# The last FFN's second row block sums in a bank of its own; last addition and store by row blocks

## The chip, the cores and the metric

One Trainium2 chip. The kernel runs as one program on all eight cores; each core computes two of the 16 sequences and nothing is exchanged. The metric is the device time of the slowest core in microseconds (us). Median before: 276.47 us.

## What is computed

Sixteen sequences of 256 rows and 256 columns pass through four residual layers: attention, an FFN, an RWKV-style block, and the same FFN again. Only the last matters here:

```python
def _L0_ffn_ref(x, w_gate, w_up, w_down):
    gate = jnp.einsum('bsd,hd->bsh', x, w_gate)
    up = jnp.einsum('bsd,hd->bsh', x, w_up)
    gated = jax.nn.silu(gate) * up
    return jnp.einsum('bsh,dh->bsd', gated, w_down)
...
x = x + _L0_ffn_ref(_layernorm(x, axis=-1), w_gate, w_up, w_down)
return x
```

The hidden width is 1024. The result is float32.

## The kernel before

A core holds its two sequences in `x`, 128 partitions by four row blocks of 256 columns (two blocks of 128 rows per sequence, `NB = 2`). The kernel calls the FFN four times, `n = 0` to `3`: the first layer's two sequences, then the last layer's two. The call `n = 3` is the last work of the program.

Every product is made of three matmuls (`products`, L205), since each float32 factor is split into a rounded part (`_hi`) and a rest (`_lo`): hi x hi, lo x hi, hi x lo.

One FFN call runs over eight blocks of 128 hidden units, `NF = 8`. For block `t`, the stage `up.n.t` puts gate and up into one of two PSUM banks (12 matmuls); ScalarE applies silu (L888); VectorE multiplies by up (`h_gate`, L1124); ScalarE rounds (L893) and VectorE or GpSimd makes the rest (`h_rest`, L493). Then `down.n.d` (`f_down`) multiplies the block's 256 rows with 128 rows of the down weights. Row block `b = 0` is first, three matmuls, then `b = 1`, three more. Both sum over all eight blocks in one PSUM bank, `ACC` (bank 5): row block 0 in its first 256 columns, row block 1 in its last 256. The last matmul of a stage raises the semaphore `down`. When `down` shows that all eight stages are done, VectorE adds the bank to `x` in one instruction of 512 columns (`f_add`, L1128) and raises `f_added`. SyncE waits for `f_added` and stores the sequence's 256 rows with one DMA of 256 KB (L551). At the end it waits until both stores have landed.

The order of work on TensorE, ScalarE, GpSimd and VectorE is written out by hand in four tables. TensorE's ends with `up.3.7 down.3.4 down.3.5 down.3.6 down.3.7`, VectorE's with `fadd.3`. Each engine runs its list in order and waits on semaphores.

The list `R` has five PSUM banks, bank 6, banks 2 to 4 and bank 7, which are handed out in turn to the uses in `BANK_USES`. There are 27 uses, the last being `fturn.3`. `take_bank` makes TensorE wait for `release` of the use that had the bank five uses earlier.

Of the kernel before, what the change touches and what calls it, by code (L numbers as in the profile page):

```python
# [23 lines left out]
ALU = mybir.AluOpType  # L24
# [4 lines left out]
P = 128  # L29
NSEQ_ALL, SEQ, HID = 16, 256, 256  # L30
NSEQ = NSEQ_ALL // CORES
NB = SEQ // P
# [7 lines left out]
NF = FF // P  # L40
# [50 lines left out]
def stages_of(text):  # L91
# [99 lines left out]
BANK_USES = [stage for stage in TENSOR_ORDER if stage[0] in ("fturn", "rturn", "proj", "rout", "key", "cr", "val") and  # L191
             (stage[0] != "val" or stage[2] == 0) and stage[:2] != ("fturn", 0)]


def after(eng, semaphore, count):

    if count > 0:
        eng.wait_ge(semaphore, count)


def products(pe, out, lhs, rhs, first, last):

    passes = ((0, 0), (0, 1), (1, 0))
    for n, (a, b) in enumerate(passes):
        mm = pe.matmul(out, lhs[a], rhs[b], start=first and n == 0, stop=last and n == 2, skip_group_check=True)  # L205
    return mm


def kernel_program(nc, x_in, w_group, w_out, rope_in, ident_in, bf_in, w_ffn, w_rwkv, cols_in, out):
    ctx = ExitStack()  # L210

    def sb(name, shape, dt=F32, c=ctx):
        return c.enter_context(nc.sbuf_tensor(name, shape, dt))

    def sem(name):
        return ctx.enter_context(nc.semaphore(name))
# [8 lines left out]
    with ctx:  # L225

        x = sb("x", [P, NSEQ * NB, HID])
# [14 lines left out]
        f_hs = [sb(f"f_h_{p}", [P, 2, SEQ], F32R) for p in ("hi", "lo")]  # L242
# [25 lines left out]
        with ExitStack() as mem:  # L268
# [14 lines left out]
        G, ACC, R = banks[0:2], banks[5], [banks[6], *banks[2:5], banks[7]]  # L283


        x_loaded = [sem(f"x_loaded{s}") for s in range(NSEQ)]
        const_loaded, cols_loaded, stored = sem("const_loaded"), sem("cols_loaded"), sem("stored")
        wg_loaded = [[sem(f"wg_loaded{b}{k}") for k in range(NK)] for b in range(WG_BUFS)]
# [18 lines left out]
        gate_up, silu, h_made, h_hi, down, f_added = (  # L307
            sem(n) for n in ("gate_up", "silu", "h_made", "h_hi", "down", "f_added"))
# [4 lines left out]
        def split(kind, n, part=0):  # L313

            for semaphore, order in zip(lo_parts[kind], (VECTOR_ORDER, SCALAR_ORDER if kind == "wgsum" else GPSIMD_ORDER)):
                pieces = [stage for stage in order if stage[0] == kind]
                if (kind, n, part) in pieces:
                    return semaphore, STEPS.get(kind, 1) * (pieces.index((kind, n, part)) + 1)
# [16 lines left out]
        def release(stage):  # L335

            kind, n, q = stage
            if kind == "fturn":
                return x_split, n + 1
            if kind == "proj":  # L340
                return rs[n][("floored", "tanh", "o_made")[q]], (1, NK, NK)[q]
            name, count = {"rturn": ("hT_ready", NK * (q + 1)), "rout": ("y_added", 1), "key": ("s_made", q + 1), "cr": ("tanh", NK + 1),
                           "val": ("u_made", 1)}[kind]
            return rs[n][name], count

        def rows(s, b, n=1):
            return x[:, s * NB + b:s * NB + b + n, :].rearrange("p o c -> p (o c)")
# [9 lines left out]
        def down_of(d):  # L357
            return [p[:, DOWN0 + d // 4, d % 4 * HID:(d % 4 + 1) * HID] for p in fw]
# [23 lines left out]
        def tables(eng, w, _):  # L382

            done, count = split("tables", w)
            eng.wait_ge(scaled, 1)
            g = gain[:, w:w + 1, :].broadcast_to([P, NB, D])
            b = bias[:, w:w + 1, :].broadcast_to([P, NB, D])
            m = m1[:, 2 * w, 0:NB * D].rearrange("p (b d) -> p b d", b=NB)
            eng.tensor_tensor(tabA[:, w, :, :], cos[:, :, :], g, ALU.mult).then_inc(done, 1)
            eng.tensor_tensor(tabB[:, w, :, :], sin[:, :, :], g, ALU.mult).then_inc(done, 1)  # L390
            eng.tensor_tensor(tabC[:, w, :, :], cos[:, :, :], b, ALU.mult).then_inc(done, 1)
            eng.tensor_tensor(m, sin[:, :, :], b, ALU.mult).then_inc(done, 1)
            eng.wait_ge(done, count - 1)
            for part in range(2):
                lo, hi = part * D // 2, (1 - part) * D // 2
                c = tabC[:, w, :, lo:lo + D // 2]
                i_ = eng.tensor_tensor(c, c, m[:, :, hi:hi + D // 2], ALU.add)
            i_.then_inc(done, 1)
# [53 lines left out]
        def wo_rest(eng, g, _):  # L452
            eng.wait_ge(wo_hi, g + 1)
            eng.tensor_tensor(wo_value(wo[1], g), wo_value(wo_raw, g), wo_value(wo[0], g).bitcast(F32),
                              ALU.subtract).then_inc(split("wolo", g)[0], 1)

        def fw_rest(eng, n, _):
            eng.wait_ge(fw_hi, n + 1)
            eng.tensor_tensor(fw[1][:, n, :], fw_raw[:, n, :], fw[0][:, n, :].bitcast(F32),
                              ALU.subtract).then_inc(split("fwlo", n)[0], 1)  # L460
# [49 lines left out]
        with nc.Block() as block:  # L510
            @block.sync
            def _(sp):
                xv = x_in.rearrange("s (b p) c -> p (s b) c", p=P)

                def load_x(s):
                    sp.dma_start(x[:, s * NB:(s + 1) * NB, :], xv[:, s * NB:(s + 1) * NB, :]).then_inc(x_loaded[s], 16)

                def load_wg(g):
                    if g >= WG_BUFS:
                        sp.wait_ge(qkv_ready, U * (LAST_OF[g - WG_BUFS] + 1))  # L520
                    for k in range(NK):
                        sp.dma_start(wg_raw[:, g % WG_BUFS, k, :], w_group[k, g]).then_inc(wg_loaded[g % WG_BUFS][k], 16)  # L522

                def load_wo(g):
                    if g >= WO_BUFS:
                        sp.wait_ge(o_projected, LAST_OF[g - WO_BUFS] + 1)
                    sp.dma_start(wo_raw[:, g % WO_BUFS, :, :], w_out[:, g * REP:(g + 1) * REP, :]).then_inc(wo_loaded[g % WO_BUFS], 16)

                load_x(0)
                sp.dma_start(ident[:, :], ident_in).then_inc(ident_loaded, 16)  # L530
                load_wg(0)
                load_x(1)
                load_wg(1)
                sp.dma_start(rope[:, :, :, :], rope_in).then_inc(const_loaded, 16)
                sp.dma_start(low[:, :, :], bf_in).then_inc(const_loaded, 16)
                load_wo(0)
                load_wg(2)
                load_wo(1)
                sp.dma_start(cols[:, :, :], cols_in).then_inc(cols_loaded, 16)
                for n in range(NFW):  # L540
                    sp.dma_start(fw_raw[:, n, :], w_ffn[:, n, :]).then_inc(fw_loaded[n], 16)
                load_wg(3)
                load_wo(2)
                load_wo(3)

                sp.wait_ge(turned["turnq"], U * NT)
                for n in range(NRW):
                    sp.dma_start(rw_raw[:, n, 0:RW_WIDTH[n]], w_rwkv[:, n, 0:RW_WIDTH[n]]).then_inc(rw_loaded[n], 16)
                for s in range(NSEQ):
                    sp.wait_ge(f_added, NSEQ + s + 1)  # L550
                    sp.dma_start(out[s].rearrange("(b p) c -> p b c", p=P), x[:, s * NB:(s + 1) * NB, :]).then_inc(stored, 16)  # L551
                sp.wait_ge(stored, NSEQ * 16)

            @block.tensor
            def _(pe):
# [147 lines left out]
                def f_down(n, d):  # L703
                    if d == 0:
                        if n == 0:
                            pe.wait_ge(s_exp, U * NT)
                        after(pe, f_added, n)
                    if n == 0 and d % 4 == 0:
                        pe.wait_ge(*split("fwlo", DOWN0 + d // 4))
                    pe.wait_ge(*split("hlo", n, d))  # L710
                    for b in range(NB):
                        mm = products(pe, ACC[:, b * HID:(b + 1) * HID], [p[:, d % 2, b * P:(b + 1) * P] for p in f_hs],
                                      down_of(d), d == 0 and b == 0, d == NF - 1)
                    mm.then_inc(down, 1)

                def r_turn(s, c):
                    turn(yh[s], take_bank("rturn", s, c), rs[s]["normed"], c).then_inc(rs[s]["turned"], 1)
# [282 lines left out]
            def _(dve):  # L1000
# [123 lines left out]
                    dve.tensor_tensor(h, h, G[t % 2][:, SEQ:2 * SEQ], ALU.mult).then_inc(h_made, 1)  # L1124

                def f_add(n, _):
                    dve.wait_ge(down, NF * (n + 1))
                    dve.tensor_tensor(rows(n % 2, 0, NB), ACC[:, :], rows(n % 2, 0, NB), ALU.add).then_inc(f_added, 1)  # L1128

# [164 lines left out]
```

## Time and profile before

| what | us |
|---|---|
| three timed runs | 277.83, 276.37, 276.47 |
| the profiled execution, its own time | 276.86 |
| its span, from the first instruction to the last, slowest core (core 2) | 274.5 |
| spans of the eight cores | 272.6 to 274.5 |
| TensorE busy in the span | 258.7 (94%) |
| VectorE, ScalarE, GpSimd busy | 219.1, 185.0, 99.7 |

The rows further down are of core 2; times are counted from its first instruction. A matmul's duration there is longer than the distance to the next one, since matmuls are pipelined. SPq is SyncE's own sequence: an issue there is the time that SyncE is held by it, and landing is counted from its start.

### The profile page before, as it was taken

The page shows a single profiled execution, that of the slowest core. Times are in us where ns is not written, and L with a number is a line of the kernel's source. Part 1 is how long each engine was busy: PE and PEld are TensorE (multiplying, and loading weights), DVE is VectorE, ACT ScalarE, POOL GpSimd, SP SyncE. Part 2 cuts the span into 40 slices and gives each one's busy share as a digit, 9 for nine tenths or more (in the row PEclk, how much of TensorE's full clock was granted, in tenths as well). Part 3 has the DMA queues.
Part 4 walks back from the last instruction along what each step waited for, and adds up shares of the span by engine and source line. Part 5 has one row for each costly group of instructions (what it writes and reads, how often), then busy time and mean ns, then how long its engine had stood idle before and what let it go on. Part 6 is the DMA issues. An engine that isn't in the chain of part 4 may idle for free.

```text
span 274.5 us, 5530 instructions; the slowest of 8 cores (272.6 to 274.5 us)
## 1 busy us (share of the span) xinstructions
PE 258.7 (94%) x1918; PEld 233.2 (85%) x1921; DVE 219.1 (80%) x471; ACT 185.0 (67%) x609; POOL 99.7 (36%) x112
## 2 busy tenths in 40 slices
PE   6787899999999999999999999999889999999993
PEld 2355677889799898999989999999678999999993
DVE  1899899998998999999976697889998865474422
ACT  1568999999779789777788964277458534434341
POOL 2124567898643775417940022120220311110020
PEclk9799999999999999999999999999999999999999
DMA  5999230000002000020195000000000000000101
GB/s 163 317 274 298 81 115 0 4 0 4 0 4 78 0 2 1 8 70 0 47 292 165 0 2 0 0 2 0 2 1 4 0 0 2 0 2 0 41 0 38
DMA packets 5290, 13.85 MB, mean 50 GB/s; under 512 B 656, under 2 KB 1936, under 8 KB 5264
## 3 DMA queue, kind: packets, MB, share of 16 engines
q1 hardware_dynamic: 5264, 13.51, 16.4%
q8 instruction: 15, 0.25, 0.4%
q14 instruction: 11, 0.09, 0.1%
HBM read 12.99 MB, written 0.52 MB: 49 GB/s over the span
## 4 chain that ended last, share of the span: by engine, by line
PE 64%; ACT 12%; DVE 6%; DMA 5%; issue 4%; POOL 4%; SPq 3%; ACTq 0%; DVEq 0%; POOLq 0%
PE bank L205 56%; DMA fw_raw<-w_ffn 5%; PE bank L617 3%; ACT sq L828 3%; ACT qn L849 2%; PE bank L644 2%; ACT probs L874 2%; PE bank L575 1%; ACT fw_hi L808 1%; SPq L522 1%; POOL m L428 1%; ACT qT_hi L817 1%; POOL m L414 1%; POOL ve L969 1%; DVE mixf L1157 1%
## 5 line engine op out<-in xcount | busy, mean ns | idle before, releaser
L205 PE MATMUL bank<-xT_hi,fw_hi 128*128 128x256 f32 x128 | 36.4, 285 | 0.0
L205 PE MATMUL bank<-xT_lo,fw_hi 128*128 128x256 f32 x128 | 35.9, 281 | 0.0
L205 PE MATMUL bank<-xT_hi,fw_lo 128*128 128x256 f32 x128 | 35.9, 280 | 0.0
L874 ACT ACTIVATE probs<-bank,negmax 128x128 f32<-128x128 f32 (+1 forms) x64 | 27.3, 474 | 1.7 <-DVE negmax L1077 1.1
L888 ACT ACTIVATE f_h<-bank 128x256 f32<-128x256 f32 x32 | 12.3, 384 | 23.7 <-PE bank L205 16.5
L849 ACT ACTIVATE qn<-bank,rstd 128x128 f32<-128x128 f32 x80 | 24.2, 415 | 3.1 <-POOL rstd L971 3.0
L971 POOL TENSOR_TENSOR rstd<-ve,half 128x4 f32<-128x4 f32 (+1 forms) x24 | 25.1, 1046 | 1.9
L205 PE MATMUL bank<-wg_hi,xT_hi 128*128 128x512 f32 (+1 forms) x64 | 23.3, 364 | 2.6 <-ACT qn L849 1.5
L1124 DVE TENSOR_TENSOR f_h<-f_h,bank 128x256 f32<-128x256 f32 x32 | 13.4, 418 | 15.0 <-ACT f_h L888 14.7
L828 ACT ACTIVATE sq<-bank 128x128 bf16<-128x128 f32 x80 | 22.3, 338 | 3.3 <-PE bank L205 3.3
L205 PEld LDWEIGHTS bank<-xT_hi,fw_hi 128*128 128x128 f32 x128 | 24.1, 189 | 0.4 <-DVE xT_lo L1118 0.3
L205 PEld LDWEIGHTS bank<-xT_lo,fw_hi 128*128 128x128 f32 x128 | 24.1, 188 | 0.0
L205 PEld LDWEIGHTS bank<-xT_hi,fw_lo 128*128 128x128 f32 x128 | 24.2, 189 | 0.0
L893 ACT CAST f_h_hi<-f_h 128x256 fp32r<-128x256 f32 x32 | 12.9, 404 | 13.7 <-PE bank L205 11.7
L205 PE MATMUL bank<-wg_hi,xT_lo 128*128 128x512 f32 (+1 forms) x64 | 21.6, 338 | 0.0
L205 PE MATMUL bank<-wg_lo,xT_hi 128*128 128x512 f32 (+1 forms) x64 | 21.6, 337 | 0.0
L205 PE MATMUL bank<-qT_hi 128*128 128x128 f32 (+1 forms) x64 | 20.2, 316 | 0.0
L780 PE MATMUL bank<-idle 128*128 128x512 bf16 x62 | 18.7, 453 | 1.5 <-POOL deps L988 1.3
L969 POOL TENSOR_TENSOR ve<-ssum,deps 128x4 f32<-128x4 f32 (+1 forms) x24 | 8.6, 359 | 30.2 <-ACT sq L828 30.2
L828 ACT ACTIVATION_READ_ACCUMULATOR sq<-bank 128x1 f32 x80 | 19.4, 269 | 0.0
L205 PE MATMUL bank<-fw_hi,f_h_hi 128*128 128x256 f32 x64 | 18.2, 285 | 0.3 <-DVE f_h_lo L493 0.3
L205 PE MATMUL bank<-wo_hi,oT_hi 128*128 128x256 f32 x64 | 18.3, 286 | 0.0
(172 smaller groups left out, 955.6 us busy)
## 6 DMA issues: line engine op xcount, KB each, us to landing
wg_raw<-w_group SPq DMA_DIRECT2D x8, 384.0 KB, 7.3
fw_raw<-w_ffn SPq DMA_DIRECT2D x6, 512.0 KB, 16.0
rw_raw<-w_rwkv SPq DMA_DIRECT2D x6, 512.0 KB, 7.5
wo_raw<-w_out SPq DMA_DIRECT2D x4, 512.0 KB, 7.1
x<-x_in SPq DMA_DIRECT2D x2, 256.0 KB, 5.2
rope<-rope_in SPq DMA_DIRECT2D x1, 512.0 KB, 8.2
out<-x SPq DMA_DIRECT2D x2, 256.0 KB, 2.7
rw_raw<-w_rwkv SPq DMA_DIRECT2D x1, 256.0 KB, 11.2
```

The costliest lines, as they stand in the source:

```text
L205: mm = pe.matmul(out, lhs[a], rhs[b], start=first and n == 0, stop=last and n == 2, skip_group_check=True)
L617: return pe.matmul(o, src, ident[:, :], start=clear, stop=False, is_transpose=True, skip_group_check=True)
L644: mm = pe.transpose(bank[:, h * P:(h + 1) * P], src, ident[:, :])
L780: pe.matmul(G[0][:, :] if tail else W[:, :], idle[:, 0:P], idle[:, :], start=True, stop=True, skip_group_check=True)
L828: a = act.activation(sq[:, u, h * D:(h + 1) * D], bank[:, at:at + D], ACT.Square, accum_out=ssum[:, u, h:h + 1])
L849: a = act.activation(qn[:, u, h * D:(h + 1) * D], bank[:, at:at + D], ACT.Copy, scale=rstd[:, u, h:h + 1])
L874: a = act.activation(probs[:, u, h * keys:(h + 1) * keys], bank[:, h * keys:(h + 1) * keys], ACT.Exp, bias=negmax[:, r:r + 1], accum_out=r ...
L888: act.activation(f_h[:, t % 2, :], G[t % 2][:, 0:SEQ], ACT.Silu).then_inc(silu, 1)
L893: act.copy(f_hs[0][:, d % 2, :], f_h[:, d % 2, :]).then_inc(h_hi, 1)
L969: pool.tensor_tensor(ve[:, u, 0:n], ssum[:, u, 0:n], deps[:, 0:n], ALU.add).then_inc(var_ready, 1)
L971: pool.tensor_tensor(rstd[:, u, 0:n], ve[:, u, 0:n], half[:, 0:n], ALU.pow).then_inc(rstd_ready, 1)
L1124: dve.tensor_tensor(h, h, G[t % 2][:, SEQ:2 * SEQ], ALU.mult).then_inc(h_made, 1)
```

## The change

In the last FFN call alone (`LAST_FFN = 3`), row block 0 sums in the first half of bank 5 as before, and row block 1 in the first half of the bank of `R` that the next use would get: 27 modulo 5 is 2, which is bank 3. `down.3.0` waits for the release of that bank's last use (`fturn.2`, so `x_split` at 3). In `down.3.7` the last matmul of each row block raises a new semaphore, `last_down`. The last `f_add` becomes two additions of 256 columns, one per row block, each of which waits for its count of `last_down` and raises `f_added`. The store of the second sequence becomes two stores of 128 KB. The order of the stages in the four tables is the same.

```diff
+        LAST_FFN = 2 * NSEQ - 1
+        LAST_ACC = [ACC[:, 0:HID], R[len(BANK_USES) % len(R)][:, 0:HID]]
+        last_down = sem("last_down")
...
-                for s in range(NSEQ):
-                    sp.wait_ge(f_added, NSEQ + s + 1)
-                    sp.dma_start(out[s].rearrange("(b p) c -> p b c", p=P), x[:, s * NB:(s + 1) * NB, :]).then_inc(stored, 16)
-                sp.wait_ge(stored, NSEQ * 16)
+                sp.wait_ge(f_added, NSEQ + 1)
+                sp.dma_start(out[0].rearrange("(b p) c -> p b c", p=P), x[:, 0:NB, :]).then_inc(stored, 16)
+                for b in range(NB):
+                    sp.wait_ge(f_added, NSEQ + b + 2)
+                    sp.dma_start(out[1, b * P:(b + 1) * P, :], x[:, NB + b, :]).then_inc(stored, 16)
+                sp.wait_ge(stored, (1 + NB) * 16)
...
                     pe.wait_ge(*split("hlo", n, d))
+                    if n == LAST_FFN and d == 0:
+                        pe.wait_ge(*release(BANK_USES[-len(R)]))
                     for b in range(NB):
-                        mm = products(pe, ACC[:, b * HID:(b + 1) * HID], [p[:, d % 2, b * P:(b + 1) * P] for p in f_hs],
-                                      down_of(d), d == 0 and b == 0, d == NF - 1)
-                    mm.then_inc(down, 1)
+                        o = LAST_ACC[b] if n == LAST_FFN else ACC[:, b * HID:(b + 1) * HID]
+                        mm = products(pe, o, [p[:, d % 2, b * P:(b + 1) * P] for p in f_hs],
+                                      down_of(d), d == 0 and (b == 0 or n == LAST_FFN), d == NF - 1)
+                        if n == LAST_FFN and d == NF - 1:
+                            mm.then_inc(last_down, 1)
+                    if n < LAST_FFN or d < NF - 1:
+                        mm.then_inc(down, 1)
...
                 def f_add(n, _):
+                    if n == LAST_FFN:
+                        for b in range(NB):
+                            dve.wait_ge(last_down, b + 1)
+                            dve.tensor_tensor(rows(n % 2, b), LAST_ACC[b], rows(n % 2, b), ALU.add).then_inc(f_added, 1)
+                        return
                     dve.wait_ge(down, NF * (n + 1))
```

TensorE's last stage, `down.3.7`, before (`fw` is the down weight, `f_h` the hidden block; the bank is the target):

```order
L205 MATMUL bank5<-fw_hi,f_h_hi 128x256 [waits hlo_vector]
L205 MATMUL bank5<-fw_lo,f_h_hi 128x256
L205 MATMUL bank5<-fw_hi,f_h_lo 128x256
L205 MATMUL bank5<-fw_hi,f_h_hi 128x256
L205 MATMUL bank5<-fw_lo,f_h_hi 128x256
L205 MATMUL bank5<-fw_hi,f_h_lo 128x256
```

The same stage now:

```order
L205 MATMUL bank5<-fw_hi,f_h_hi 128x256 [waits hlo_vector]
L205 MATMUL bank5<-fw_lo,f_h_hi 128x256
L205 MATMUL bank5<-fw_hi,f_h_lo 128x256
L205 MATMUL bank3<-fw_hi,f_h_hi 128x256
L205 MATMUL bank3<-fw_lo,f_h_hi 128x256
L205 MATMUL bank3<-fw_hi,f_h_lo 128x256
```

Nothing moved; the three matmuls of row block 1 have another target, and TensorE has 1768 rows in both programs.

VectorE's end, from the gate products of the last hidden blocks to the last addition, before:

```order
L1124 TENSOR_TENSOR f_h<-f_h,bank1 128x256 [waits silu]
L1124 TENSOR_TENSOR f_h<-f_h,bank0 128x256 [waits silu]
L1124 TENSOR_TENSOR f_h<-f_h,bank1 128x256 [waits silu]
L493 TENSOR_TENSOR f_h_lo<-f_h,f_h_hi 128x256 [waits h_hi] x2
L1128 TENSOR_TENSOR x<-bank5,x 128x512 [waits down]
```

And now:

```order
L1135 TENSOR_TENSOR f_h<-f_h,bank1 128x256 [waits silu]
L1135 TENSOR_TENSOR f_h<-f_h,bank0 128x256 [waits silu]
L1135 TENSOR_TENSOR f_h<-f_h,bank1 128x256 [waits silu]
L496 TENSOR_TENSOR f_h_lo<-f_h,f_h_hi 128x256 [waits h_hi] x2
L1141 TENSOR_TENSOR x<-bank5,x 128x256 [waits last_down]
L1141 TENSOR_TENSOR x<-bank3,x 128x256 [waits last_down]
```

One addition of 512 columns has become two of 256, each with a wait of its own.

SyncE's end, from the loads of the RWKV weights on, before:

```order
L548 DMA rw_raw<-w_rwkv 128x1024 [waits turnq_turned]
L548 DMA rw_raw<-w_rwkv 128x1024 x5
L548 DMA rw_raw<-w_rwkv 128x512
L551 DMA out<-x 128x2x256 [waits f_added] x2
L510 UNCONDITIONAL_BRANCH [waits stored]
```

And now:

```order
L551 DMA rw_raw<-w_rwkv 128x1024 [waits turnq_turned]
L551 DMA rw_raw<-w_rwkv 128x1024 x5
L551 DMA rw_raw<-w_rwkv 128x512
L553 DMA out<-x 128x2x256 [waits f_added]
L556 DMA out<-x 128x256 [waits f_added] x2
L513 UNCONDITIONAL_BRANCH [waits stored]
```

The second of two whole stores has become two of half its size, each behind its own wait.

## Rows read from the trace of the kernel before

**Rows 1.** End of the chain that ended last: start us, us, what.

```profile
268.98 1.73 PE bank L205 x12
...
270.73 0.69 DVE x L1128
```

**Rows 2.** Timeline, TensorE, `down.3.7`: start us, us, engine, line, op, out<-in, shape.

```profile
269.79 0.29 PE L205 MATMUL bank<-fw_hi,f_h_hi 128*128 128x256 f32 x1
269.92 0.29 PE L205 MATMUL bank<-fw_lo,f_h_hi 128*128 128x256 f32 x1
270.04 0.30 PE L205 MATMUL bank<-fw_hi,f_h_lo 128*128 128x256 f32 x1
270.18 0.28 PE L205 MATMUL bank<-fw_hi,f_h_hi 128*128 128x256 f32 x1
270.30 0.28 PE L205 MATMUL bank<-fw_lo,f_h_hi 128*128 128x256 f32 x1
270.41 0.28 PE L205 MATMUL bank<-fw_hi,f_h_lo 128*128 128x256 f32 x1
```

**Rows 3.** Timeline behind it, VectorE and SyncE; in brackets idle before, and releaser.

```profile
270.73 0.69 DVE L1128 TENSOR_TENSOR x<-bank,x 128x512 f32<-128x512 f32 x1 [1.09 <-PE bank L205]
271.45 0.40 SPq L551 DMA_DIRECT2D out<-x  x1
```

**Rows 4.** The two stores to `out`, and what SyncE waited for last (us, times, longest).

```profile
DMA to landing us min/median/max: 2.6/2.7/2.7
...
SPq L510 <- DMA out<-x: 2.3, 1, 2.3
```

**Rows 5.** Windows behind the last issue; last columns: granted clock, DMA share, GB/s.

```profile
272.15:272.40 0.25, 0.00 (x0) 0.00 (x0) 0.00 (x0) 0.00 (x0) 0.00 (x0) 1.00 0.08 29
272.40:272.65 0.25, 0.00 (x0) 0.00 (x0) 0.00 (x0) 0.00 (x0) 0.00 (x0) 1.00 1.00 348
272.65:272.90 0.25, 0.00 (x0) 0.00 (x0) 0.00 (x0) 0.00 (x0) 0.00 (x0) 1.00 0.99 340
272.90:273.15 0.25, 0.00 (x0) 0.00 (x0) 0.00 (x0) 0.00 (x0) 0.00 (x0) 1.00 0.93 316
273.15:273.40 0.25, 0.00 (x0) 0.00 (x0) 0.00 (x0) 0.00 (x0) 0.00 (x0) 1.00 0.06 17
```

**Rows 6.** Page, costliest groups: the gate product; busy us, mean ns, idle before.

```profile
L1124 DVE TENSOR_TENSOR f_h<-f_h,bank 128x256 f32<-128x256 f32 x32 | 13.4, 418 | 15.0 <-ACT f_h L888 14.7
```

**Rows 7.** Timeline: two VectorE instructions in a row, and the addition of FFN call 2.

```profile
255.58 0.42 DVE L1124 TENSOR_TENSOR f_h<-f_h,bank 128x256 f32<-128x256 f32 x1 [1.31 <-ACT f_h L888]
255.91 0.42 DVE L493 TENSOR_TENSOR f_h_lo<-f_h,f_h_hi 128x256 fp32r<-128x256 f32 x1
...
256.99 0.28 PE L205 MATMUL bank<-fw_hi,f_h_lo 128*128 128x256 f32 x1
257.10 0.28 PE L205 MATMUL bank<-xT_hi,fw_hi 128*128 128x256 f32 x1
...
257.30 0.69 DVE L1128 TENSOR_TENSOR x<-bank,x 128x512 f32<-128x512 f32 x1 [0.97 <-PE bank L205]
```

**Rows 8.** Timeline, TensorE, from an up stage to `down.3.0` and on to the next up.

```profile
258.41 0.28 PE L205 MATMUL bank<-xT_hi,fw_lo 128*128 128x256 f32 x1
258.53 0.28 PE L205 MATMUL bank<-fw_hi,f_h_hi 128*128 128x256 f32 x1
...
259.12 0.29 PE L205 MATMUL bank<-fw_hi,f_h_lo 128*128 128x256 f32 x1
259.25 0.28 PE L205 MATMUL bank<-xT_hi,fw_hi 128*128 128x256 f32 x1
```

**Rows 9.** The seven loads of L548 (ns min/median/max, starts), and ten us of window.

```profile
L548 SPq DMA_DIRECT2D rw_raw<-w_rwkv x7: 328/433/481, 134.9 to 137.7; - x7
...
138.00:148.00 10.00, 9.45 (x72) 8.54 (x71) 7.44 (x20) 9.63 (x21) 3.10 (x2) 1.00 0.96 279
```

**Rows 10.** The splittings of the turned x (L1118): ns min/median/max, first and last start.

```profile
L1118 DVE TENSOR_TENSOR xT_lo<-bank,xT_hi x4: 678/686/691, 142.4 to 249.8; 128x512 fp32r<-128x512 f32 x4
```

## The prediction

> **What bounds the kernel now.** I read the chain of work that ended last first, and only its end, because the diff touches nothing before the last FFN. Up to 268 us it is TensorE. The last 12 products (the down stages of hidden blocks 6 and 7) take 1.73 us, and behind them stands one addition of 0.69 us [rows 1]. The timeline shows the hand-overs. The last product starts at 270.41 and the addition at 270.73 [rows 2, 3], so the signal arrives 0.32 us after the start of the last product. The addition ends at 271.42 and SyncE issues the store at 271.45, for 0.40 us [rows 3]. Nothing else runs after that. SyncE then sits 2.3 us until the store has landed [rows 4], so it lands at 271.45 + 0.40 + 2.3 = 274.15 and the span ends at 274.5, 0.35 us later.
>
> The windows split those 2.7 us. The DMA engines are idle until about 272.38 and busy for (0.08 + 1.00 + 0.99 + 0.93 + 0.06) x 0.25 = 0.77 us, ending near 273.17 [rows 5]. That is 0.93 us from issue to the first byte, 0.77 to 0.79 of data, and 0.98 from the last byte to the semaphore. Of the last 3.8 us, from the end of the last product (270.69) to the end of the span, the only terms that grow with size are the addition and the 0.77 us of data. Everything else is hand-over.
>
> **The change, part by part.**
>
> *The first row block ends earlier.* In the last down stage the three products of row block 0 come first: they start at 269.79, 269.92 and 270.04, and those of block 1 run from 270.18 to 270.41 [rows 2]. The signal for block 0 now follows the product at 270.04. With the same 0.32 us, its addition starts at 270.36. That a signal comes this fast while TensorE runs on is seen in the FFN before: product at 256.99, addition at 257.30, that is 0.31 us [rows 7], with the next stage's products right behind it.
>
> *Two additions of 256 columns instead of one of 512.* The nearest row for one is the gate product, also one operand from PSUM and 128x256: 418 ns [rows 6]. The first runs from 270.36 to 270.78. The second needs the signal of the last product, unchanged at 270.73, and VectorE. VectorE starts the next instruction of this size 0.33 us after the last one (255.58 and 255.91 [rows 7]), so it is free at 270.69 and the second starts at 270.73 and ends at 271.15. Should it have to wait for the end of the first, it starts at 270.78 and ends at 271.20.
>
> *Two stores of 128 KB instead of one of 256 KB.* The first is issued at 270.78 + 0.03 = 270.81 and holds SyncE to 271.21. The only thing queued behind it on SyncE is the second store's own wait. The sum for the second store is then set by SyncE, not by the addition: seven issues in a row start 2.8 us apart from first to last, 0.47 each, for a median of 0.43 [rows 9], so some 0.04 us lies between two. It goes out at 271.25, since the other reckoning (addition done at 271.15 to 271.20, plus 0.03) comes out earlier. Against 271.45 that is **0.20 us gained**, with 0.18 to 0.27 as the ends (0.27 if only the addition counted).
>
> *Less data behind the last issue.* Half of 0.77 is 0.385 us, **0.38 us gained**. The first half moves from 270.81 + 0.93 = 271.74 to 272.12 and the second from 272.18 to 272.56, so the engines are free when the second comes. It lands at 272.56 + 0.98 = 273.54 instead of 274.15. No row shows a store of half the size, so the bounds are 0 (a store of any size lands in the 2.6 to 2.7 us of the two in the trace [rows 4]) and 0.39. I take the upper end, because the windows show the engines saturated at 340 to 348 GB/s, and so the time going with bytes. The Trainium skill, DMA: Bandwidth & Descriptors, section on the anatomy of one DMA, puts a DMA of the GpSimd path at about 2.0 us plus bytes at 436 GB/s; 131 KB would then be worth 0.30 us, and the whole sum 0.50 instead of 0.58. The windows measured here say 340, and they decide.
>
> *A bank of its own, at nothing.* Number and order of products stay. What is new is that the target bank changes inside each down stage (8 times) and between two down stages in a row (3 times). Such a switch stands in the trace wherever an up stage meets a down stage: 0.12 us from 258.41 to 258.53, and 0.13 from 259.12 to 259.25 [rows 8]; inside one bank the starts are 0.11 to 0.14 apart [rows 2]. So 11 switches cost 0 to 0.11 us; I take 0. The added wait on TensorE, for the release of that bank, is for the third splitting of a turned x out of four; even the fourth starts at 249.8 [rows 10], and the product that waits starts at 258.53. Nothing is queued behind a wait that is already met. The added signal of the fourth product from the end holds nothing: the products of every down stage so far end in one, and the next starts 0.11 to 0.13 us later (256.99 to 257.10 [rows 7], 259.12 to 259.25). The wait of the final barrier counts to 48 instead of 32 and ends with the second store.
>
> *Sum.* 0.20 + 0.38 = 0.58 us off the profiled execution, 276.86 to 276.28 (its span is 274.5; 2.4 us lie around it and stay). The profiled execution stands 0.39 above the median of the runs shown, 276.47, so the median goes to **275.9**. The ends of the terms give 0.18 - 0.11 = 0.07 up to 0.27 + 0.39 = 0.66 us of gain. About 0.5% (1.38 us) is what a measurement can tell from no change, and even the largest sum is half of that: I call it no change that can be measured. The three timed runs, 276.37 to 277.83, are wider apart than the whole effect.
>
> **The rivals.**
>
> *The half store is as slow as the whole one.* Then only the earlier issue counts: 0.20 us, 276.3. For it: 1.9 of the 2.7 us lie outside the stretch in which data moves. Against it speak the saturated windows [rows 5].
>
> *The change does not bring the first block forward.* If the signal of the fourth product from the end is not seen until TensorE has drained, the first addition starts at 270.73, the second 0.33 later at 271.06 and ends at 271.48; its store goes out behind the first one (271.18 + 0.44 = 271.62), 0.17 later than now, and gains 0.38 in data: 0.21 us, 276.3. Against it stand the 0.31 us after the product at 256.99 [rows 7], measured while TensorE ran on.
>
> *Slower: the second store waits for the first.* If its data could not move until the first store is acknowledged, the first would be done at 272.12 + 0.98 = 273.10, and the second at 273.10 + 0.38 + 0.98 = 274.46, that is 0.31 us later than now: 276.8; with its own 0.93 us of start as well, 1.24 later: 277.7. It decides as soon as the first acknowledgement comes after 272.8. Against it: seven loads issued 0.47 us apart kept the engines at a share of 0.96 for 10 us [rows 9], which leaves no gap of that size between one and the next. For it: those were loads, and no two stores overlap in this trace. The Trainium skill, same page, section on queues, rings and completion order, says that a semaphore's increment lands only after every earlier write of that DMA engine, and that data descriptors carry no barrier; by that only the increments queue up, in the order in which the data goes anyway, and this rival falls.
>
> **How the numbers follow.** Forecast (0.4 to 0.66 us of gain) 0.70; half store as slow 0.14; signal not early 0.08; second store waits 0.08. The likeliest is 275.9. The cases reach from 275.8 to 276.8, the dear form of the last to 277.7; the timed and profiled executions, without the highest, lie 0.5 apart, and that is put on the lower side in full and on the upper in part: range 275.2 to 276.9. Faster by over 0.5% (under 275.1) needs twice my largest sum and could only be scatter: 0.04. Slower by over 0.5% (above 277.85) needs the dearest form of the last rival and some scatter: 0.02. The rest, 0.94, is within 0.5%.
>
> **What would show it.** In the profile of the changed kernel: the first addition starts some 0.3 us after the product that is fourth from the end, and before the last product has ended; two additions of about 0.42 us; the last issue 0.84 us after the last product's start (now 1.04); one stretch of DMA of about 0.4 us per store, with the first over when the second begins; from the last issue to landing 2.3 us. The distance from the last product's start to the end of the span, 4.1 us now, is 3.5. The prediction is wrong if the pitch of the products in the last down stages grows, if the second store's data starts only after the first has landed, or if the time moves by more than 1 us with the end unchanged: then it came from somewhere that the diff does not name.

## The result, and the profile after

| | before | after |
|---|---|---|
| median of 21 runs each, us | 277.21 | 275.46 |
| lowest, us | 276.25 | 275.12 |
| the profiled execution, its own time | 276.86 | 276.29 |
| its span, slowest core | 274.5 | 274.5 |
| time outside that span | 2.36 | 1.79 |

The ratio of after to before is 0.9949, with a 95% interval of 0.9934 to 0.9963. That is 1.4 us less, 1.0 to 1.8, where the prediction said 0.58. Two runs of the changed kernel and one of the kernel before took over 300 us and are left out of the ratio and of what follows. The 277.21 is high for the kernel before: in the three later sessions its median is 276.48 to 276.60, 1.0 to 1.1 us above 275.46, so that some 0.3 of the 1.4 us may be scatter in the runs of before. The median lies inside the stated range, 275.2 to 276.9, but the gain is about twice the sum, and the experiments are mostly about the other half.

The end of the chain of waits after the change (start us, us, what), which answers to [rows 1]. The additions are now released by the ninth of the last twelve products:

```profile
269.90 1.36 PE bank L205 x9
...
271.29 0.78 DVE x L1141 x2
```

The timeline of the same stretch, answering to [rows 2, 3]: TensorE's `down.3.7` from its first product on, VectorE's two additions in one row, SyncE's two stores in one row.

```profile
270.72 0.29 PE L205 MATMUL bank<-fw_hi,f_h_hi 128*128 128x256 f32 x1
...
270.96 0.28 PE L205 MATMUL bank<-fw_hi,f_h_lo 128*128 128x256 f32 x1
271.09 0.28 PE L205 MATMUL bank<-fw_hi,f_h_hi 128*128 128x256 f32 x1
...
271.29 0.78 DVE L1141 TENSOR_TENSOR x<-bank,x 128x256 f32<-128x256 f32 x2 [0.72 <-PE bank L205]
271.32 0.28 PE L205 MATMUL bank<-fw_hi,f_h_lo 128*128 128x256 f32 x1
271.74 0.82 SPq L556 DMA_DIRECT2D out<-x  x2
```

The first addition starts 0.33 us after the last product of row block 0 (270.96), and while TensorE is still at work: the last product starts after it. Both additions are over 0.75 us after the start of the last product, against 1.01 before. SyncE starts the first store 0.42 us after the start of the last product and is done with both at 1.24; before, its one issue ended at 1.44. That is 0.20 us earlier. The spans of 274.5 and 274.5 in the table say nothing about this, since in the profiled execution of the changed kernel the last product started 0.91 us later (271.32 against 270.41).

The stores to `out` (ns min/median/max, starts; then us to landing), and SyncE's last wait, answering to [rows 4]:

```profile
L556 SPq DMA_DIRECT2D out<-x x2: 344/388/431, 271.7 to 272.1; - x2
L553 SPq DMA_DIRECT2D out<-x x1: 398/398/398, 258.9 to 258.9; - x1
...
DMA to landing us min/median/max: 1.7/1.9/2.3
...
SPq L513 <- DMA out<-x: 1.5, 1, 1.5
```

The whole store of the first sequence, in the same execution and core, takes 2.3 us to land; the two halves take 1.7 and 1.9. The windows of the two halves, answering to [rows 5] (last columns: granted clock, DMA share, GB/s):

```profile
272.50:272.75 0.25, 0.00 (x0) 0.00 (x0) 0.00 (x0) 0.00 (x0) 0.00 (x0) 1.00 0.56 197
272.75:273.00 0.25, 0.00 (x0) 0.00 (x0) 0.00 (x0) 0.00 (x0) 0.00 (x0) 1.00 0.93 303
273.00:273.25 0.25, 0.00 (x0) 0.00 (x0) 0.00 (x0) 0.00 (x0) 0.00 (x0) 1.00 0.71 242
273.25:273.50 0.25, 0.00 (x0) 0.00 (x0) 0.00 (x0) 0.00 (x0) 0.00 (x0) 1.00 0.89 295
273.50:273.75 0.25, 0.00 (x0) 0.00 (x0) 0.00 (x0) 0.00 (x0) 0.00 (x0) 0.74 0.05 12
```

The two stretches of data follow each other with only a dip between them. The first half lands at about 271.74 + 1.7 = 273.44, when the data of the second are nearly through. The second store does not wait for the first.

One profiled core is not enough for a sum of 0.6 us, because the landing of a whole store varies from 2.1 to 2.8 us between cores and executions of kernels with the end of before (in one of them, e11, up to 3.0). So I took, from the timelines of all eight cores of a profiled execution, the distance from the start of the last product to the end of the core's span, and its mean. Before it is 3.76 us (3.55 to 4.09), after it is 3.25 (3.02 to 3.50). The longest span of the eight cores, whose median is 273.6 us over 19 executions of the changed kernel and 274.2 over 35 of the kernel before in the next session, says the same.

So the end of the span gained about what was predicted, and something else was gained outside it. In 19 executions of the changed kernel the time exceeded the longest span of the eight cores by 1.76 to 1.88 us. The one profiled execution of before shows 2.36.

### The profile page after: what moved, and what is told of

The parts are those of the page before. It is cut to its first block, busy times and chain, and to the rows that moved or that the text cites. A ratio compares the mean times of both kernels' runs of the same rounds, so it can differ in the third digit from the quotient of the medians.

```text
span 274.5 us, 5535 instructions; the slowest of 8 cores (272.4 to 274.5 us)
## 1 busy us (share of the span) xinstructions
PE 258.7 (94%) x1921; PEld 233.5 (85%) x1921; DVE 219.2 (80%) x472; ACT 185.2 (67%) x609; POOL 99.9 (36%) x112
## 4 chain that ended last, share of the span: by engine, by line
PE 64%; ACT 12%; DVE 6%; DMA 6%; issue 4%; POOL 4%; SPq 3%; ACTq 0%; POOLq 0%; DVEq 0%
PE bank L205 56%; DMA fw_raw<-w_ffn 6%; PE bank L622 3%; ACT sq L839 3%; PE bank L649 2%; ACT qn L860 2%; ACT probs L885 2%; PE bank L580 1%; SPq L525 1%; ACT fw_hi L819 1%; POOL m L431 1%; ACT qT_hi L828 1%; POOL ve L980 1%; POOL rstd L982 1%; POOL m L417 1%
```

## The experiments

Theory A is the prediction's: only the hand-overs at the end count. Theory B says that about half a microsecond comes from outside the span. All comparisons are with runs of the kernel before on the same chip, in the same session; its time outside the span is 2.34 (2.16 to 2.43) beside e4 to e7 and 2.37 (2.20 to 2.48) beside e8 to e11. The tail in the first row is that of the profiled execution of before, from the earlier session. "Outside" is the time less the longest span of the eight cores, as median and ends; "tail" is the distance from the last product's start to the end of the span, as mean of the eight cores of the profiled execution.

| run | ratio, 95% interval | outside, us | tail, us |
|---|---|---|---|
| before, beside e0 to e3 | | 2.35 (2.21 to 2.50) | 3.76 |
| e0_same | 1.0000 (0.9983 to 1.0018) | 2.32 (2.20 to 2.40) | 3.68 |
| e1_sem | 1.0006 (0.9992 to 1.0021) | 2.38 (2.26 to 2.45) | 3.93 |
| e2_store | 0.9999 (0.9984 to 1.0014) | 2.39 (2.16 to 2.45) | 3.86 |
| e3_add | 0.9975 (0.9962 to 0.9987) | 1.82 (1.76 to 2.05) | 3.60 |
| e4_twoadds | 0.9978 (0.9957 to 0.9998) | 1.83 (1.80 to 1.99) | 3.89 |
| e5_pewait | 0.9997 (0.9984 to 1.0011) | 2.33 (2.21 to 2.47) | 3.83 |
| e6_memset | 0.9985 (0.9965 to 1.0005) | 1.81 (1.77 to 1.88) | 3.75 |
| e7_signal | 1.0004 (0.9987 to 1.0020) | 2.35 (2.19 to 2.49) | 3.93 |
| e8_undo | 0.9973 (0.9947 to 1.0000) | 2.31 (2.21 to 2.39) | 3.18 |
| e9_early | 0.9932 (0.9912 to 0.9953) | 1.84 (1.83, 1.84) | 3.61 |
| e10_two | 0.9947 (0.9926 to 0.9967) | 2.12 (2.06, 2.18) | 3.83 |
| e11_eight | 0.9962 (0.9943 to 0.9982) | 1.81 (1.76 to 1.85) | 4.34 |

**The kernel before once more.** No edit.

> The kernel before, unchanged, once more. It gives the spans of the cores beside the time for every execution. Theory A (the prediction: only the hand-overs at the end count, 0.6 us) expects a ratio of 1.000 and the time outside the slowest core's span at 1.8 us, as in the 21 executions of the changed kernel (1.76 to 1.88), so that the 2.36 of the one profiled execution was an exception. Theory B (about half of the 1.4 us measured lies outside the span of the slowest core, and comes with the changed end of the program) expects 2.3 to 2.4 us outside the span in every execution here.

Twelve executions lie 2.20 to 2.40 us outside the span, and 35 of the kernel before beside them 2.21 to 2.50. The 2.36 was no exception; the changed kernel is different. Theory A falls for the part outside the span.

**The semaphore alone.**

```diff
+        last_down = sem("last_down")
         x_loaded = [sem(f"x_loaded{s}") for s in range(NSEQ)]
```

> The kernel before, with the semaphore last_down allocated where the change allocates it and used by nothing; every later semaphore gets another number. Theory A expects a ratio of 1.000. Theory B, in the form that one more semaphore shortens something outside the span, expects 0.998 (0.5 us less) and 1.8 us outside the span.

2.38 us outside and no change in time: the semaphore brings nothing.

**The divided store alone.**

```diff
-                for s in range(NSEQ):
-                    sp.wait_ge(f_added, NSEQ + s + 1)
-                    sp.dma_start(out[s].rearrange("(b p) c -> p b c", p=P), x[:, s * NB:(s + 1) * NB, :]).then_inc(stored, 16)
-                sp.wait_ge(stored, NSEQ * 16)
+                sp.wait_ge(f_added, NSEQ + 1)
+                sp.dma_start(out[0].rearrange("(b p) c -> p b c", p=P), x[:, 0:NB, :]).then_inc(stored, 16)
+                sp.wait_ge(f_added, NSEQ + 2)
+                for b in range(NB):
+                    sp.dma_start(out[1, b * P:(b + 1) * P, :], x[:, NB + b, :]).then_inc(stored, 16)
+                sp.wait_ge(stored, (1 + NB) * 16)
```

> The kernel before with the last store alone divided: after the whole addition, SyncE issues two stores of 128 KB one behind the other. Theory A: the second issue is 0.40 to 0.44 us later than the only one of before, and its data are over no earlier (the DMA engines move the same 256 KB from the first issue on), so the end is where it was or up to 0.05 us later: ratio 1.000. If a half store lands 0.4 to 0.5 us sooner whatever stands before it, the two cancel as well. Theory B, in the form that the smaller last store shortens something outside the span: 0.998 and 1.8 us outside the span.

The timeline of its slowest core, VectorE's last addition and SyncE's two stores:

```profile
271.16 0.69 DVE L1130 TENSOR_TENSOR x<-bank,x 128x512 f32<-128x512 f32 x1 [1.07 <-PE bank L205]
271.88 0.82 SPq L553 DMA_DIRECT2D out<-x  x2
```

Two issues hold SyncE 0.82 us where one took 0.40. The remaining wait is shorter for it, 2.01 us on average from the last issue's end to the span's end against 2.32, and the tail, 3.86, is among those of the kernels with one store. A smaller last store buys nothing unless it is also issued earlier.

**Own bank and two additions, one store.** The change with its loop over row blocks in SyncE's program replaced:

```diff
-                for b in range(NB):
-                    sp.wait_ge(f_added, NSEQ + b + 2)
-                    sp.dma_start(out[1, b * P:(b + 1) * P, :], x[:, NB + b, :]).then_inc(stored, 16)
-                sp.wait_ge(stored, (1 + NB) * 16)
+                sp.wait_ge(f_added, NSEQ + NB + 1)
+                sp.dma_start(out[1].rearrange("(b p) c -> p b c", p=P), x[:, NB:2 * NB, :]).then_inc(stored, 16)
+                sp.wait_ge(stored, NSEQ * 16)
```

> The change without its divided store: own bank, two additions of 256 columns, then one store of 256 KB behind the second. Theory A: the issue goes out 0.27 us earlier than before (addition ends at 0.74 instead of 1.01 us after the start of the last product), the landing takes as long as before: ratio 0.999, 0.27 us less. Theory B, in the form that the new bank and the new instructions on TensorE and VectorE carry the rest: 0.997, 0.8 us less or more, with 1.8 us outside the span.

The timeline of its slowest core, the two additions, the last product and the store:

```profile
269.89 0.79 DVE L1140 TENSOR_TENSOR x<-bank,x 128x256 f32<-128x256 f32 x2 [0.71 <-PE bank L205]
269.94 0.28 PE L205 MATMUL bank<-fw_hi,f_h_lo 128*128 128x256 f32 x1
270.71 0.39 SPq L555 DMA_DIRECT2D out<-x  x1
```

The issue starts 0.77 us after the last product's start (269.94 to 270.71), against 1.04 before: the 0.27 us that both theories expected. The time falls by 0.69 us, and outside the span it is 1.82. So the half microsecond comes with this part: the bank, the wait, the signal or VectorE's additional instruction. The next four take these one by one.

**Two additions out of the one bank.**

```diff
                     dve.wait_ge(down, NF * (n + 1))
+                    if n == 2 * NSEQ - 1:
+                        dve.tensor_tensor(rows(n % 2, 0), ACC[:, 0:HID], rows(n % 2, 0), ALU.add)
+                        dve.tensor_tensor(rows(n % 2, 1), ACC[:, HID:2 * HID], rows(n % 2, 1), ALU.add).then_inc(f_added, 1)
+                        return
```

> The kernel before with the last addition alone divided: behind the wait for all eight down stages, two additions of 256 columns out of the same bank, one f_added behind the second, one store. The second starts 0.33 us after the first and ends 0.07 us later than the one addition of before. What is asked is the time outside the slowest core's span (before 2.2 to 2.5, own bank with two additions 1.8 to 2.05). Theory B1 (one more instruction on VectorE brings it): 1.8, and the time falls by 0.45 us. Theories B2 (TensorE's added wait), B3 (TensorE's added signal) and B4 (none of them alone, a chance of where the program's end comes to lie): 2.35, and the time rises by 0.07 us.

The end got later as expected: the second addition starts 0.34 us after the first and SyncE issues 1.10 us after the last product's start, 0.06 later than before. Yet the kernel is faster, and 1.83 us lie outside the span.

**TensorE's added wait alone.**

```diff
                     pe.wait_ge(*split("hlo", n, d))
+                    if n == 2 * NSEQ - 1 and d == 0:
+                        pe.wait_ge(*release(BANK_USES[-len(R)]))
```

> The kernel before with the added wait alone: down.3.0 waits for the release of bank 3, which it doesn't use here. Outside the span: B2 (TensorE's added wait) 1.8 and the time 0.5 us less; B1, B3 and B4 2.35 and the time unchanged. The wait is met long before, so inside the span all expect nothing.

2.33 us outside and no change. Not the wait.

**One memset on VectorE.**

```diff
+                    if n == 2 * NSEQ - 1:
+                        dve.memset(spare[:, :], 0.0)
                     dve.wait_ge(down, NF * (n + 1))
```

> The kernel before with one memset of a single column on VectorE while it waits for the last product (it is idle there for 1.1 us). Outside the span: B1 1.8 and the time 0.5 us less; B2, B3, B4 2.35 and the time unchanged. Inside the span all expect nothing.

1.81 us outside, in all eight executions between 1.77 and 1.88. The ratio alone, 0.9985 with an interval that reaches 1.0005, would not have settled it; the time outside the span does, since the lowest of the kernel before beside it is 2.16. A memset of one column, which takes 0.06 us in a pause, brings the same half microsecond as the change. Its timeline, the memset and the last addition:

```profile
269.64 0.06 DVE L1128 MEMSET spare<- 128x1 f32 x1
270.77 0.69 DVE L1130 TENSOR_TENSOR x<-bank,x 128x512 f32<-128x512 f32 x1 [1.07 <-PE bank L205]
```

**TensorE's added signal alone.**

```diff
+        last_down = sem("last_down")
...
                         mm = products(pe, ACC[:, b * HID:(b + 1) * HID], [p[:, d % 2, b * P:(b + 1) * P] for p in f_hs],
                                       down_of(d), d == 0 and b == 0, d == NF - 1)
+                        if n == 2 * NSEQ - 1 and d == NF - 1 and b == 0:
+                            mm.then_inc(last_down, 1)
```

> The kernel before with the added signal alone: the last product of row block 0 in down.3.7 raises last_down, and nobody waits for it. Outside the span: B3 (TensorE's added signal) 1.8 and the time 0.5 us less; B1, B2, B4 2.35 and the time unchanged. Inside the span all expect nothing.

2.35 us outside and no change. Not the signal.

**The change with VectorE's number of instructions restored.**

```diff
                         dve.wait_ge(rs[s]["x_added"], 1)
-                    dve.memset(spare[:, :], 0.0)
+                    if n < LAST_FFN:
+                        dve.memset(spare[:, :], 0.0)
```

> The changed kernel less one instruction on VectorE: the memset of one column ahead of the statistics of the last FFN call is left out, so VectorE has as many instructions as before the change; the end is that of the change. Theory B1 (the number of VectorE's instructions sets half a microsecond outside the span): 2.35 us outside the span instead of 1.8, and a ratio of 0.9982 to the kernel before, the 0.45 to 0.5 us inside the span alone. Theory C (the 0.5 us belongs to the changed end itself, and that one memset brought it too is another matter): 1.8 outside the span, ratio 0.995 to 0.996.

This undoes the disputed half alone. Outside the span it is back at 2.31 us, and the tail stays short, 3.18. The ratio of 0.9973 is wide, 0.9947 to 1.0, and holds the 0.9982 of B1; theory C's 0.995 lies just inside as well, so it is the time outside the span that decides here too. B1 holds for one instruction more and for taking one away from the changed kernel.

**One memset at the beginning; two; eight.** All three write into a new tile of 32 bytes per partition, allocated behind `spare`:

```diff
-        spare = sb("spare", [P, 1])
+        spare, extra = sb("spare", [P, 1]), sb("extra", [P, 8])
...
                 def ln_stat(s, _):
+                    if s == 0:
+                        dve.memset(extra[:, 0:1], 0.0)
```

and, for two and eight, ahead of the last addition:

```diff
+                    if n == 2 * NSEQ - 1:
+                        for k in range(8):
+                            dve.memset(extra[:, k:k + 1], 0.0)
```

> The kernel before with one memset of one column as VectorE's first instruction, while it waits for the first load (into a tile of its own). B1, number alone: 1.8 us outside the span and 0.5 us less time. D (it matters that the instruction stands at VectorE's end, where it fills a pause): 2.35 and no change.

> The kernel before with two such memsets ahead of the last addition. If only odd or even counts: back at 2.35 us outside the span and no change in time. If it is a longer period or a threshold: 1.8 and 0.5 us less.

> The kernel before with eight such memsets ahead of the last addition, 0.5 us of work in a pause of 1.1 us at most. A period of 2, 4 or 8 instructions: 2.35 us outside the span and no change in time. A longer one or a threshold: 1.8 and 0.5 us less.

The place does not matter: 1.84 us outside with the memset as VectorE's first instruction. With eight it is 1.81, so that no short period puts it back. With two, the two executions show 2.06 and 2.18, between the two values; neither expectation fits, and how the number sets the time stays open. All three were also faster inside the span than was expected, e11 in spite of a long tail; that is told under the last heading.

## Why the prediction was right and where it was wrong

- **The first row block's signal comes while TensorE runs on: right.** 0.33 us after its last product, where 0.32 was taken over from [rows 2, 3] and 0.31 from [rows 7]. The rival that it comes late falls.
- **The issue 0.20 us earlier: right.** SyncE's last issue ends 1.23 to 1.24 us after the last product's start on all eight cores, against 1.42 to 1.44. It starts at 0.81, where 0.84 was forecast. As worked out, SyncE holds up the second store, though by little, since the second addition ends at 0.75; e3, where the addition alone counts, shows the 0.27 that was given as the other end.
- **The half store lands 0.38 us sooner: right within the scatter.** From the end of the last issue to the end of the span it is 2.01 us in the changed kernel and 1.95 in e8, against 2.25 to 2.50, mean 2.38, in the six profiled kernels with the end of before that the next point but one names: 0.40 us less, where single kernels differ by 0.25. In one execution and core a half lands 0.4 to 0.6 us sooner than a whole store (2.3 against 1.7 and 1.9).
- **The bank at no cost: right.** The last stretch of TensorE before the chain passes to ScalarE and VectorE for 1.0 us (267.98 to 268.98 before) has 174 products in 20.71 us before and 20.69 after, with most of the switches of bank in it.
- **The sum inside the span: right.** The six profiled kernels with the end of before (before, e0, e1, e5, e6, e7) have tails of 3.68 to 3.93, mean 3.81; the two with the changed end 3.25 and 3.18, mean 3.22. That is 0.6 us, where 0.58 was predicted. (e9 to e11 have the end of before too, with a new tile as well; theirs are 3.61, 3.83 and 4.34.) The moment at which the last byte moves shows it with far less scatter. Read from windows of 0.05 us, it comes 2.78 to 2.84 us after the last product's start on every core of those six kernels, 2.52 to 2.57 in e3, and 2.21 to 2.27 in the changed kernel and e8: 0.58 us earlier on the mean of the cores. The rest of the tail, behind the last byte, is 0.7 to 1.4 us on single cores of all these kernels.
- **"2.4 us lie around it and stay": wrong.** This is the step that failed. They did not stay: 1.8 us are left, 0.53 less than the 2.35 of before. The prediction counted the added instruction of VectorE by its place and time, and took for granted that what lies outside the span doesn't know of it. Runs e4, e6 and e8 show that one instruction more on VectorE takes the half microsecond away and one less brings it back, while the semaphore (e1), one instruction more on SyncE (e2), and TensorE's wait and signal (e5, e7) do nothing.
- **The call "no change that can be measured", and 0.04 for faster by over 0.5%: too sure.** 0.6 inside and 0.53 outside make 1.1 us, inside the measured 1.0 to 1.8. The middle, 0.51%, stands just beyond the bound, and the case had been written off as scatter. That the median still lies in the stated range is luck: the range goes lower than the sum by an allowance for scatter, 0.5 us, which happens to be the size of the missing term.

What the half microsecond is remains open. It was not tried with other numbers than one, two and eight more and one less, nor on ScalarE or GpSimd. The trace shows nothing of it: the queues that fetch instructions have the same 15 and 11 packets in the profile before and after, and VectorE has 471 and 472 recorded instructions. The Trainium skill, Runtime: NRT & Kernel Launch, section on instruction fetch, says that a program is brought in by blocks of 256 instructions and that crossing a block costs little. By that, a block's boundary at the program's end would be a candidate, but that is not shown: no run here tells what is fetched outside the span, and 2.06 and 2.18 us with two more instructions don't look like a single boundary.

The slow rival, a second store that waits for the first, falls by the windows above. The Trainium skill, DMA: Bandwidth & Descriptors, section on the anatomy of one DMA, puts most of the fixed time of a DMA of the GpSimd path on the receipt of the last write. Here, with stores that SyncE issues, the last byte of the changed kernel's second store moves at about 273.51 and SyncE's wait ends at 272.56 + 1.5 = 274.06. That is 0.55 us of the 1.5 that are not data; before it was 0.98 of 1.9. So a third to a half lies there in these two stores, not most of it. The time behind the last byte is also what varies most between cores: to the end of the span it is 0.75 to 1.30 us before and 0.75 to 1.26 after, so it has no visible part in the gain.

## What to carry to other kernels

At a program's end, divide the last addition and the last store by row blocks, here in separate banks (no run tried whether the bank of its own is needed), and work out the gain from three rows: the signal's delay, the time that SyncE is held per store, and the DMA engines' busy stretch. A division of the store alone buys nothing (e2). Where an effect of half a microsecond is at stake, compare the spans and the time around them separately: a single instruction more or less on one engine moved the latter by as much as the whole change moved the former.

## What the runs showed that was not expected

**VectorE's length and the time outside the span** is the one: 0.53 us for a memset of 0.06 us.

**With a new tile of 32 bytes TensorE was faster.** In e9, e10 and e11 the time inside the span fell as well. The same 174 products ahead of that pause, all of them from the last two FFN calls, stand in the chain of waits of the kernel before like this (start us, us, what):

```profile
247.27 20.71 PE bank L205 x174
```

The same in e6, which has the memset without the new tile:

```profile
247.34 20.69 PE bank L205 x174
```

And in e9, which has both:

```profile
246.73 20.29 PE bank L205 x174
```

In the three kernels with the tile it is 20.29, 20.26 and 20.23 us, in the eleven others 20.69 to 20.71: 116 to 117 ns per product instead of 119; the granted clock of the stretch is 1.00 in the three shown. From the load of the RWKV weights to the first store, the median core took 122.3 to 122.4 us with the tile and 123.1 to 123.2 in the eleven kernels without it. By the order in which the program allocates, the tile moves every later one, `f_xhat`, `xT` and the hidden blocks among them, by 32 bytes. That this is the cause is not shown: the tile without a memset was not tried, nor which of the moved tiles does it, nor the tile together with the change.

**The landing of a whole store** takes 2.1 to 2.8 us in kernels with the same end, and differs between cores of one execution. The windows show where. Before, the last byte moves 1.75 to 1.80 us after the issue's start on every core, and the time behind it differs. In e11's profiled execution it is the data themselves: 1.4 to 1.7 us pass from the first byte to the last, for 0.81 to 0.83 us of DMA work, where the kernel before needs 0.8 to 0.9 us for 0.75 to 0.78. That is the long tail of e11, 4.23 to 4.44 on its eight cores, and why it comes is open.
